# Cross-attention with exact row maxima on one core: which half of the array the row-max matmuls use at each place of the instruction order

## What was changed

`max_chunk` tells for a max item n which query tile, which head of the group, which chunk of keys and which half it works on. Both TensorE and VectorE call it. The change swaps the two halves within each pair of items, so that an even n takes half 1 and an odd n half 0. The place in `max_part` to which the maximum goes is swapped with it, so the same 52 maxima are computed; the positions of the items, the number of matmuls and every wait stay as they are. With the half in brackets, the order of TensorE between two values items was E(0) M(0) E(1) M(1) E(0) M(0) E(1) M(1) and becomes E(0) M(1) E(1) M(0) E(0) M(1) E(1) M(0), where E is an exp item and M a max item.

```diff
--- before.py
+++ after.py
@@ -313,7 +313,7 @@
 
             lt, rest = divmod(n, A_PER_UNIT // LT)
             hh, rest = divmod(rest, 2 * FULL_CHUNKS)
-            return lt, hh, rest // 2, rest % 2
+            return lt, hh, rest // 2, 1 - rest % 2
 
         def slot(*item):
 
```

## The program it belongs to

```python
q = hidden_state @ Wq + bq                       # (4, 256, 256)
k = encoder_hidden_state @ Wk + bk               # (4, 1601, 64)
v = encoder_hidden_state @ Wv + bv
q = q.reshape(b, l, KVH, GROUPS, HD).transpose(0, 2, 3, 1, 4)   # KVH 8, GROUPS 4, HD 8
k = k.reshape(b, s, KVH, HD).transpose(0, 2, 1, 3)
v = v.reshape(b, s, KVH, HD).transpose(0, 2, 1, 3)
scores = jnp.einsum('bkgld,bksd->bkgls', q, k) * scale
scores = scores + encoder_attention_mask[:, :, None, :, :]      # the mask is all zeros
attn = jax.nn.softmax(scores, axis=-1)
out = jnp.einsum('bkgls,bksd->bkgld', attn, v)
...
```

## Baseline

| what | before |
|---|---|
| median of 3 runs | 973.54 us |
| profiled execution: its time / its span | 974.65 us / 972.9 us |
| mean granted clock of TensorE | 0.928 |
| PE busy | 858.3 us (88%) |
| PEld busy | 358.8 us (37%) |
| DVE busy | 739.4 us (76%) |
| ACT busy | 567.0 us (58%) |
| POOL busy | 127.1 us (13%) |

### Profiler output for the unedited kernel

The page is one execution under the profiler, slowest core; times in us unless marked ns, Lnnn a source line. Parts: engine busy times, 40 slices in busy tenths (PEclk is TensorE's granted clock), DMA queues, the critical chain, the costliest instruction groups (busy, mean ns, idle before and its releaser), DMA issues. The chain is left out here.

```text
span 972.9 us, 13692 instructions
## 1 busy us (share of the span) xinstructions
PE 858.3 (88%) x5179; PEld 358.8 (37%) x5179; DVE 739.4 (76%) x1339; ACT 567.0 (58%) x1062; POOL 127.1 (13%) x179
## 2 busy tenths in 40 slices
PE   3399999999999899999989999999876989966878
PEld 3232333222324222222422222222134556745666
DVE  3498778798887978988788898999006877858656
ACT  3512866887885788788578887777862131110122
POOL 2100000000000000000000000000702533543100
PEclk9655999999999999999999999999997799988889
DMA  8702000011100002010000000000000000000001
GB/s 312 232 1 87 2 2 1 2 32 49 69 1 2 1 1 80 2 69 2 1 2 1 2 1 2 2 1 1 1 1 1 0 1 1 1 1 0 1 0 44
DMA packets 18027, 24.50 MB, mean 25 GB/s; under 512 B 2972, under 2 KB 16424, under 8 KB 17960
## 3 DMA queue, kind: packets, MB, share of 16 engines
q1 hardware_dynamic: 17528, 23.40, 7.1%
q10 hardware_dynamic: 432, 0.20, 0.1%
HBM read 22.35 MB, written 1.05 MB: 24 GB/s over the span
## 5 line engine op out<-in xcount | busy, mean ns | idle before, releaser
L841 DVE TENSOR_REDUCE max_part<-p_ring 128x1 f32<-128x512 f32 x768 | 478.6, 683 | 61.8 <-PE p_ring L593 53.3
L735 ACT ACTIVATE probs<-p_sc 128x512 f32<-128x512 f32 (+1 forms) x832 | 434.3, 600 | 123.2 <-PE p_sc L625 123.1
L593 PE MATMUL p_ring<-k_t,q_t 64*128 64x512 bf16 (+1 forms) x1024 | 253.7, 349 | 16.5 <-DVE max_part L841 10.2
L625 PE MATMUL p_sc<-q_t,k_t 64*128 64x512 bf16 (+1 forms) x832 | 244.4, 391 | 18.5 <-ACT probs L735 12.9
L645 PE MATMUL p_pv<-probs,v_aug 128*32 128x512 f32 (+1 forms) x1664 | 224.9, 613 | 0.1
L625 PEld LDWEIGHTS p_sc<-q_t,k_t 64*128 64x128 bf16 (+1 forms) x832 | 61.9, 94 | 298.1 <-ACT probs L735 229.2
L593 PEld LDWEIGHTS p_ring<-k_t,q_t 64*128 64x128 bf16 x1024 | 73.6, 98 | 86.2 <-DVE max_part L841 49.6
L453 POOL TENSOR_TENSOR max_split<-neg_max,zeros 128x16 bf16<-128x16 f32 x16 | 3.5, 220 | 506.7 <-DVE neg_max L851 506.7
L645 PEld LDWEIGHTS p_pv<-probs,v_aug 128*32 128x32 f32 (+1 forms) x1664 | 32.9, 108 | 59.9 <-ACT probs L735 48.5
L1473 DVE TENSOR_TENSOR_SCAN states<-w_all,states,kv_in 128x256 f32<-128x256 f32 x64 | 48.6, 831 | 0.3
L1115 PE MATMUL bank<-mixed,w_t 128*128 128x256 f32 x128 | 35.0, 423 | 7.4 <-issue 7.4
(11 more groups left out here) (172 smaller groups left out, 791.8 us busy)
## 6 DMA issues: line engine op xcount, KB each, us to landing
mask<-in_mask_Bx1xSxS_ff_dram SPq DMA_DIRECT2D x4, 1601.0 KB, 9.0
ctx_nat<-in_ctx_dram SPq DMA_DIRECT2D x4, 1536.0 KB
probs<-in_mask_Bx1xSxS_ff_dram SPq DMA_DIRECT2D x1, 1601.0 KB, 17.1
w_nat<-in_mask_Bx1xSxS_ff_dram SPq DMA_DIRECT2D x1, 1601.0 KB, 20.5
x_bat<-in_x_dram SPq DMA_DIRECT2D x4, 256.0 KB
x_nat<-in_x_dram SPq DMA_DIRECT2D x1, 1024.0 KB
out_dram<-o_nat SPq DMA_DIRECT2D x4, 256.0 KB, 2.1
q_t<-max_t SPq DMA_DIRECT2D x32, 6.0 KB
```

What stands on the lines that cost most here:

```text
L593: mm = pe.matmul(out[:, at:at + s1 - s0], q_t[rows, u, h, lt * P:(lt + 1) * P], k_t[rows, u, s0:s1], start=True, stop=not masked)
L625: mm = pe.matmul(out, k_t[rows, u, t * P:t * P + r], q_t[rows, u, heads, :], start=True, stop=not masked)
L735: act.activation(probs[0:r, t_buf(u, t), score_tile(j), :], p_sc[0:r, e % SCORE_BUFFERS, :], ACT.Exp).then_inc(exp_done, 1)
L841: ins = dve.tensor_reduce(max_part[:, lt, half, hh, k:k + 1], sc, AX.X, ALU.max)
```

## Timing with the edit

Run time went down by 3.7%.

The changed kernel takes 937.74 us (median of 4 runs, 936.47 to 938.82), against 973.03 us for the kernel before in the same comparison: a ratio of 0.9634, interval 0.9613 to 0.9654, or 35.3 us less. The forecast was 952 us, in a range of 932 to 968 us.

The account below looks back on a forecast made before the run. A loop over TensorE and ScalarE was taken to set the pace, with VectorE's 2.49 us for four maxes limiting the gain. Tiles summed as 135 x 0.1 + 60 x 0.15 = 22 us less, forecast 952 us, range 932 to 968 us.

Parts of the forecast that it names:

- plain tile: A key tile beside maxima without preparation between: 2.61 us before, claimed to gain about 0.1 us, nine of 13 tiles.
- the loop of TensorE and ScalarE: In one key tile, 2.61 us, the fourth exp matmul needs the first exp's bank; would fall to about 2.38 us.
- The matmuls start together: Matmuls on opposite halves start together, so values follow the fourth exp about 0.22 us sooner.
- The front of the tile: Three max-then-exp pairs become four exp-then-max pairs; exps keep their times, every max starts about 0.22 us earlier.
- VectorE as the new limit: In a tile, VectorE needs 0.623 us for each max, 2.49 us for four, so a plain tile gains about 0.1 us.
- The counts: Of 208 tiles, 195 run beside maxima; the sum is 135 x 0.1 + 60 x 0.15 = 22 us.
- longer tiles: Tiles with preparation between, which leave VectorE idle: 60 of them, estimated to gain 0.15 us each.
- The other side: Where a max matmul waits for VectorE, the exp behind starts 0.22 us later; about 980 us, slower given 0.07.

## Afterwards

### Why the prediction was right, and what it had wrong

**The cause.** The kernel became 35.3 us faster because the values matmuls of each key tile start 0.22 us sooner. A plain tile is a loop: the first exp matmul, ScalarE's exponential that frees its bank, the fourth exp matmul 1.07 us later, the values, and the next tile's first exp matmul 1.00 us after those. The step from the fourth exp matmul to the values was 0.54 us, since a row-max matmul on the same half of the array had to run between; on the opposite half it runs at the same time, and the step is 0.32 us. The tile goes from 2.61 to 2.39 us. Exchanging the halves only beside the third and fourth exps gave the whole gain (938.75 us, against 974.11 us for the kernel before in that comparison), only beside the first and second none (973.56 us), and moving that one max behind the values without exchanging any half gave it as well (937.2 us). Of the 37.2 us by which the two profiled executions differ, up to 3 us may not be from this: they lie in eight tiles in which the granted clock was low for some time, in six of them not for the same time in both.

**What sets the pace before the change.** The prediction named the loop of TensorE and ScalarE, through the fourth exp's bank, with VectorE close behind. That held: with VectorE's reductions cut to half their columns, the plain tile of the kernel before stayed at 2.607 us.

**The matmuls start together.** The prediction read from one pair in the trace (both at 502.00 us) that matmuls on opposite halves run at the same time, and that the new order would make such a pair of the fourth exp and the fourth max. The trace of the changed kernel shows them both at 536.00 us. The Trainium skill, "TensorEngine Tiling (Array Packing)", section "Tiling Modes", says that tiles of the array work independently of each other; by that the pair costs as much as one matmul, and the trace agrees (values 0.32 us behind the pair, 0.31 us behind a lone max before).

**The front of the tile: wrong, without consequence.** The prediction said that the kernel before has three pairs in a tile, each a max with the exp behind it, that the exps keep their times, and that every max starts 0.22 us earlier. The trace of the kernel before has two pairs, the first two exps (529.44) and the first two maxes (529.67). After the change the second exp starts 0.23 us behind the first (535.15 after 534.92) where it started with it, and the second max keeps its place, 0.23 us behind the first exp in both. This costs nothing, as ScalarE still makes its four exponentials of a tile without a gap (2.06 us) and the fourth exp matmul keeps its place.

**VectorE as the new limit: wrong.** The prediction held that the loop alone would fall to 2.38 us, but that four reductions need 4 x 0.623 = 2.49 us of VectorE, so that a plain tile would gain only 0.1 us (2.61 to 2.49 is 0.12). It gained 0.206 us (2.607 to 2.401). The 0.623 us was busy time divided by count, over the whole kernel. A reduction on its own lasts 0.68 us, and back to back they start every 0.597 us, as each overlaps the one before; the 0.623 is a mix of both. Timeline of the changed kernel, VectorE:

```profile
532.99 12.66 DVE L841 TENSOR_REDUCE max_part<-p_ring 128x1 f32<-128x512 f32 x21
```

From the first start to the last that is (12.66 - 0.68) / 20 = 0.599 us for each. VectorE's time for four is 4 x 0.597 = 2.39 us, which just lets the loop's full gain through. With the reductions cut to half, the changed kernel's plain tile stayed at 2.39 us, so the loop and not VectorE sets it still.

**The counts: wrong, and partly a matter of luck.** The prediction had 135 plain tiles and 60 with preparation between, 195 beside maxima. The trace has 89 and 102, 191 in all. For the plain tiles too high a count and too small a gain pull against each other: 135 x 0.1 = 13.5 us was predicted and 18.3 us measured. For the longer tiles 60 x 0.15 = 9 us was predicted and 16.0 us measured, or 13.0 us in 94 tiles without those that had a low clock. That is 0.14 us for each, close to the 0.15, but it is a mean of unlike tiles: 57 of the 94 gained the full 0.21 us, 19 nothing, three lost; what holds each of the others was not tried. The sum is 34.3 us where the prediction had 22. So the time lies inside the range with the right cause, while the two terms of the sum were both too small.

**The other side.** The prediction feared that an exp behind a max that waits for VectorE would now start 0.22 us later, and ScalarE then hold up the values. The pattern is there. Timeline of TensorE in the changed kernel:

```profile
162.91 0.39 PE L593 MATMUL p_ring<-k_t,q_t 64*128 64x512 bf16 x1 [0.38 <-DVE max_part L841]
163.14 0.38 PE L625 MATMUL p_sc<-q_t,k_t 64*128 64x512 bf16 x1
164.01 0.39 PE L593 MATMUL p_ring<-k_t,q_t 64*128 64x512 bf16 x1 [0.50 <-DVE max_part L841]
```

In the kernel before, the first two of these started together (168.02 and 168.04). This tile and its two likes in later batches became 0.21 us longer, 0.64 us in all. But the values came at 164.33, 0.32 us behind a fourth max that had itself waited for VectorE, and not behind the exp. So in these three tiles VectorE's work, which had not moved, took back what the tile before had gained. It did not become the rule.

### What to carry to other kernels

When two kinds of small matmuls alternate on two halves of the array, how many pairs run together is not the question; ask which matmul stands directly ahead of the step that closes the loop, and put that one on the other half or behind the step. Find the loop from the waits inside one steady tile (here the fourth exp's wait for ScalarE, then the gap to the values), and take one period apart before pricing anything. For how fast an engine can go, read the spacing in a stretch where it never waits, not busy time divided by count.

### What the runs showed of the hardware

Matmuls on the two halves of the array did not always start in the order of the program. In the kernel before, the order is exp on half 0, max on half 0, exp on half 1, max on half 1; in the trace the two exps start 0.007 us apart (529.44) and both maxes 0.22 us later (529.67). The plain tiles whose four maxes are all of 512 columns, 77 of the 89, all show it. A max whose half is busy is passed there by the exp behind it, whose half is free.

I had not expected that a VectorE reduction of 128x512 from PSUM costs less in a row than alone: 0.68 us for a lone one, 0.597 us from start to start when they follow each other without a wait, and for 128x256 0.42 us and 0.332 us. The overlap of about 0.08 us is the same for both sizes.
